# Shorter lags and another order of steps in an attention pipeline, with one copy moved from ScalarE to VectorE

## The chip, the core and the metric

The kernel runs on one core of a Trainium2 chip. The time is device microseconds of one execution, the median of three runs; lower is better. The core has TensorE (PE, with its weight loads as PEld), VectorE (DVE), ScalarE (ACT), GpSimd (POOL) and SyncE (SP), each with a program of its own that it works through in order. They wait for one another by semaphores.

## The reference

Two layers, each an attention times a gated mixture of experts, on 1024 tokens of width 256. The change touches the attention of layer 0 alone, whose core is this:

```
q  = rope(rmsnorm(x @ Wq + bq))            # 16 heads, 128 wide
lk = rope(rmsnorm(x @ Wlk + blk)); lv = x @ Wlv + blv
cs = concat(q @ ck.T * scale masked, q @ sink_k * scale)   # 64 compressed keys and a sink
ctx_c = softmax(cs) @ concat(cv, sink_v)
ls = q @ lk.T * scale, where 0 <= pos_q - pos_k <= 128
ctx_l = softmax(ls) @ lv
out = (0.5 * (ctx_c + ctx_l)) @ Wo + bo
```

Here `ck` and `cv` are keys and values made of blocks of 16 tokens, and each query has two softmaxes, one over its window and one over the compressed keys and the sink.

## The kernel before

The stage works on 16 heads, one after another, each in T = 8 tiles of 128 tokens. The five engines run the same loop: `step(i, p)` is head number i (p is its parity, for double buffers), and inside it t runs over the 8 tiles. A tile goes through these steps, and each later step has a lag, the number of tiles by which it stands behind the projection, plus a whole head, as the norm needs half a head's sums first:

- `project` (PE, L732): q, k and v of one tile, six matmuls into one of two PSUM banks. `bias` (DVE, L812) adds the bias and writes RAW. TensorE's projection of tile t waits for the bias of tile t-2.
- `square` (ACT, L903) and `square_sums` (DVE, L822 to L828): sums of squares of half a head, four tiles. `scale` (POOL, L77 to L82, L980, L987) takes the reciprocal root in small steps, scales q and k and makes the rotated halves SW. `rope` (DVE, L836 and L840) then writes ROT for four tiles.
- `turn` (PE, L741) transposes q and k of a tile; `copy_qk` (ACT, L909) copies them to QKT.
- `scores` (PE, L750, L752, L754): the mask, the window's scores and those of the compressed keys, into one of two PSUM banks. `maxima` (DVE, L846 and L847), `exps` (ACT, L917 and L919, each with the read of its accumulator), `normalise` (DVE: the reciprocal L853, the scales L855 and L856).
- `turn_p` (PE, L761 and L762) transposes the probabilities; `copy_pt` (ACT, L927 and L928) copies them; `values` (PE, L773 and L775) multiplies by the values. `copy_ctx` (ACT, L933) copies four tiles of context, 128x512, from PSUM to BIG.
- Once a head the next head's weights are split into an upper part (`upper_weights`, ACT, L895) and a lower one (`lower_weights`, DVE, L817).

`lagged(i, t, lag)` gives the head and tile that a step with that lag takes in iteration t. What an engine does in an iteration, and in which order, is written out in its `step`, and no scheduler changes it. The first and the last two steps run outside the loop, with the missing heads left out. The lags are set in one line:

```
LAG_TURN, LAG_SCORES, LAG_NORMALISE, LAG_TURN_P, LAG_VALUES = 2, 3, 4, 5, 6
```

After the stage the output projection begins (L1291). The functions that the change touches, with what calls them:

## Time and profile before

| | us |
|---|---|
| median of three runs | 1432.02 (1430.24 to 1433.08) |
| the profiled execution: its own time, its span | 1433.08, 1431.4 |
| busy in the span: PE, DVE, ACT, POOL | 1354.4, 981.3, 682.5, 514.2 |
| granted TensorE clock, mean over the span | 0.99 |
| the changed stage, first weight split (L895) to the next phase's first matmul (L1291) | 252.4 to 650.2 |

The span is the time from the first to the last instruction. Busy time is an average over stages of different kinds, so what a change in one stage is worth has to be read from that stage: which engine has no gaps there, and what the others wait for. A matmul's recorded duration overlaps with that of the next, and so do the records of neighbours on VectorE, so the cost of a step is read from the distance between starts.

### The profile page before, as it was taken

Reading aid. Unit: us, or ns where it says so; the run is one execution under the profiler, and the core shown is the slowest. Engines: PE = TensorE matmul, PEld = TensorE weight load, DVE = VectorE, ACT = ScalarE, POOL = GpSimd, SP = SyncE. Lnnn points to the kernel's source line nnn. Section 1 sums busy time; section 2 is a strip of 40 time slices with the busy share of each in tenths; the row PEclk is TensorE's granted clock in tenths of the full one; section 3 lists DMA queues with packets and bytes.
Section 4 is the critical chain, followed back from the end, with each engine's and each line's share of the span. In section 5 each row is a group of like instructions: output and inputs, shape, how many; then the busy total and the mean of one; then the engine's idle time right before and its main releaser. Section 6 shows DMA issues by size and latency. Waiting matters only on the chain. (4 is left out here: it accounts for less than half of the span.)

```text
span 1431.4 us, 25257 instructions
## 1 busy us (share of the span) xinstructions
PE 1354.4 (95%) x6899; PEld 1032.9 (72%) x6899; DVE 981.3 (69%) x2451; ACT 682.5 (48%) x1810; POOL 514.2 (36%) x1097
## 2 busy tenths in 40 slices
PE   4899999799999999999978999999999999999999
PEld 4678888699999999988856565656555555656577
DVE  5575555699998989981566867676776768676411
ACT  2234333367676767670025453545464555546410
POOL 2142211576767676741111223232213222231130
PEclk9999999999999999999999999999999999999999
DMA  6643430110000100001000020101000010101000
GB/s 197 151 125 108 110 104 0 34 35 20 31 23 26 27 23 28 6 2 46 1 4 18 15 64 9 35 15 33 16 21 19 15 32 15 32 8 53 16 23 22
DMA packets 48759, 55.83 MB, mean 39 GB/s; under 512 B 17721, under 2 KB 43409, under 8 KB 48689
## 3 DMA queue, kind: packets, MB, share of 16 engines
q1 hardware_dynamic: 48688, 55.04, 13.8%
q8 instruction: 26, 0.43, 0.1%
q14 instruction: 45, 0.36, 0.1%
HBM read 53.45 MB, written 1.31 MB: 38 GB/s over the span
## 5 line engine op out<-in xcount | busy, mean ns | idle before, releaser
L1689 ACT ACTIVATE PT<-PS 128x512 f32<-128x512 f32 (+3 forms) x384 | 185.2, 490 | 251.8 <-PE PS L1215 248.6
L1248 PE MATMUL PS<-PT,V 128*65 128x512 f32 (+3 forms) x768 | 290.0, 486 | 7.2 <-DVE BIG L1517 3.7
L1820 POOL TENSOR_SCALAR_AFFINE_SELECT PT<-PT 128x128 f32<-128x128 f32 x256 | 88.4, 352 | 351.3 <-ACT PT L1689 350.6
L1213 PE MATMUL PS<-QH,KHL 128*128 128x512 f32 (+3 forms) x384 | 199.0, 518 | 0.0
L1467 DVE CUSTOM_DVE_ANT_0 PS<-PS,MASKW 128x128 f32<-128x128 f32 (+3 forms) x256 | 126.0, 496 | 93.3 <-PE PS L1229 71.0
L1248 PEld LDWEIGHTS PS<-PT,V 128*65 128x65 f32 x768 | 98.4, 137 | 94.2 <-issue 45.7
L1229 PE MATMUL PS<-KHL,QH 128*128 128x512 f32 (+3 forms) x384 | 137.6, 360 | 9.1 <-DVE MN L1467 6.0
L1215 PE MATMUL PS<-QL,KH 65*128 65x512 f32 (+3 forms) x384 | 133.3, 348 | 0.0
L1808 POOL TENSOR_TENSOR TMP<-RAW,T 128x160 f32<-128x160 f32 x128 | 67.5, 548 | 163.4 <-DVE RAW L1483 99.3
L1471 DVE TENSOR_REDUCE MN<-PS 128x1 f32<-128x512 f32 x128 | 87.5, 684 | 31.5 <-PE PS L1229 31.5
L732 PE MATMUL PS<-WRH,XH 128*128 128x384 f32 x256 | 97.7, 382 | 6.6 <-DVE RAW L812 3.7
L1261 PE MATMUL PS<-WR,XNT 128*128 128x384 f32 x256 | 96.2, 501 | 4.1 <-DVE RAW L1483 3.9
L1213 PEld LDWEIGHTS PS<-QH,KHL 128*128 128x128 f32 x384 | 72.9, 190 | 37.2 <-issue 18.1
L625 DVE TENSOR_TENSOR BIG<-BIG 128x512 f32<-128x512 f32 x48 | 43.0, 895 | 80.6 <-ACT BIG L589 71.3
L1215 PEld LDWEIGHTS PS<-QL,KH 65*128 65x128 f32 x384 | 73.0, 190 | 30.2 <-issue 14.3
L1229 PEld LDWEIGHTS PS<-KHL,QH 128*128 128x128 f32 x384 | 73.5, 192 | 23.8 <-DVE MN L1467 9.7
L1713 ACT ACTIVATE QH<-PS 64x512 fp32r<-64x512 f32 x128 | 75.2, 587 | 32.3 <-PE PS L1284 30.5
L589 ACT ACTIVATE BIG<-PS 128x512 f32<-128x512 f32 x48 | 28.7, 598 | 124.4 <-PE PS L554 124.4
L732 PE MATMUL PS<-WRH,XL 128*128 128x384 f32 x256 | 87.8, 343 | 0.0
L732 PE MATMUL PS<-WRL,XH 128*128 128x384 f32 x256 | 87.7, 343 | 0.0
L812 DVE TENSOR_TENSOR RAW<-PS,BR 128x384 f32<-128x384 f32 x128 | 70.7, 553 | 21.3 <-PE PS L732 19.7
L773 PE MATMUL PS<-PT,RAW 128*128 128x128 f32 x480 | 74.9, 276 | 1.9 <-ACT PT L928 1.9
(243 smaller groups left out, 3347.3 us busy)
## 6 DMA issues: line engine op xcount, KB each, us to landing
WR<-in_w SPq DMA_DIRECT2D x24, 384.0 KB, 3.3
ROWS<-reciprocals SPq DMA_DIRECT2D x32, 256.0 KB, 3.5
BIG<-routing_weights SPq DMA_DIRECT2D x16, 384.0 KB, 5.7
BR<-in_b SPq DMA_DIRECT2D x24, 192.0 KB, 3.1
BIG<-routing_weights SPq DMA_DIRECT2D x16, 256.0 KB, 4.9
BIG<-in_gate_t SPq DMA_DIRECT2D x8, 384.0 KB, 5.9
BIG<-in_up_t SPq DMA_DIRECT2D x8, 384.0 KB, 6.5
BIG<-in_down_t SPq DMA_DIRECT2D x8, 384.0 KB, 7.0
```

The source lines that it names most:

```text
L732: ins = nc.tensor.matmul(PS[:, B_PJ + t % 2, 0:QKV], a[:, k, t * P:(t + 1) * P], w[:, p, k, :], start=(k == 0 and x == 0), stop=(k == KT - ...
L773: nc.tensor.matmul(out, RAW[:, p, t - 1 + a, 2 * HD0:3 * HD0], PT0[:, t % 2, a * P:(a + 1) * P], start=(a == (0 if t else 1)), stop=False)
L1213: nc.tensor.matmul(bank, KHL[:, p, j * P:(j + 1) * P], QH[:, hh, first:first + w], start=True, stop=False)
L1215: ins = nc.tensor.matmul(bank, KH[:, p, j * P:(j + 1) * P], QL[:, hh, first:first + w], start=False, stop=True)
L1229: nc.tensor.matmul(bank, QH[:, hh, t * P:(t + 1) * P], KHL[:, p, first:first + w], start=True, stop=True).then_inc(m_scored, 1)
L1248: ins = nc.tensor.matmul(PS[0:HD1 + 1, B_O, first - half * 512:512], V1[:, p, j, :], PT[:, at:at + w], start=(j == 0), stop=end)
L1261: ins = nc.tensor.matmul(PS[:, bank, 0:QKV], XNT[:, k, t * P:(t + 1) * P], WR1[:, p, k, :], start=(k == 0), stop=(k == KT - 1))
L1467: v.tensor_tensor_reduce(out=bank, in0=bank, in1=MASKW[:, 512 - w:512], scale=-1.0, scalar=-FAR, op0=ALU.add, op1=ALU.min, accum_out=dst). ...
L1471: v.tensor_reduce(dst, bank, AX, ALU.max, negate=True).then_inc(m_reduced, 1)
L1689: nc.scalar.activation(PT[:, at:at + w], PS[:, B_ST + c % 3, 0:w], ACT.Exp).then_inc(expd, 1)
L1713: nc.scalar.activation(QH[rows, slot, b * 512:b * 512 + 512], PS[0:HD1, B_PJ if b else B_T, :], ACT.Copy).then_inc(q_upper, 1)
L1820: g_.affine_select(out=x, in_=x, pattern=[[1, P]], compare_op=ALU.is_ge, fill=zero, base=0, channel_multiplier=-1).then_inc(kept, 1)
```

## The change

The lags become 1 for the turn, 2 for the scores, 4 for the turn of the probabilities and 5 for the values; normalise has a lag of 3, one more than the scores. On each of the three engines the order within an iteration changes, and the copy of the context goes from ScalarE to VectorE. The sizes and the arithmetic stay.

```diff
--- before.py
+++ after.py
@@ -694,7 +694,7 @@
         Q0 = QKT[:, 0, :]
         K0 = QKT[:, 1, :]
 
-        LAG_TURN, LAG_SCORES, LAG_NORMALISE, LAG_TURN_P, LAG_VALUES = 2, 3, 4, 5, 6
+        LAG_TURN, LAG_SCORES, LAG_TURN_P, LAG_VALUES = 1, 2, 4, 5
         B_PJ, B_QK, B_S, B_PT, B_CTX = 0, 2, 3, 5, 6
 
         def lagged(i, t, lag):
@@ -779,18 +779,18 @@
                     for t in range(T):
                         if real(i, H0):
                             project(i, p, t)
+                        h, u = lagged(i, t, LAG_TURN)
+                        if real(h, H0):
+                            turn(h, u)
                         h, u = lagged(i, t, LAG_SCORES)
                         if real(h, H0):
                             scores(h, 1 - p if t >= LAG_SCORES else p, u)
-                        h, u = lagged(i, t, LAG_TURN)
+                        h, u = lagged(i, t, LAG_TURN_P)
                         if real(h, H0):
-                            turn(h, u)
+                            turn_p(h, u)
                         h, u = lagged(i, t, LAG_VALUES)
                         if real(h, H0):
                             values(h, 1 - p if t >= LAG_VALUES else p, u)
-                        h, u = lagged(i, t, LAG_TURN_P)
-                        if real(h, H0):
-                            turn_p(h, u)
                 step(0, 0)
                 step(1, 1)
                 with pe.Fori(2, H0 - 1, 2) as i:
@@ -856,26 +856,33 @@
                     v.tensor_scalar(PB[:, s, 2 * P:WIDTH0], PB[:, s, 2 * P:WIDTH0], RS[:, s, 1:2], 0.5,
                                     ALU.mult, ALU.mult).then_inc(p_ready, 1)
 
+                def copy_ctx(h, f):
+                    dve.wait_ge(ctx_done, T * h + 4 * f + 4)
+                    v.tensor_copy(CTXT[:, h, f * 512:(f + 1) * 512], PS[:, B_CTX + f, :]).then_inc(ctx_copied, 1)
+
                 def step(i, p):
                     for t in range(T):
-                        if t == 1 and real(i - 1, H0):
-                            rope(i - 1, 1 - p, 0)
-                        if t == 5 and real(i - 1, H0):
-                            rope(i - 1, 1 - p, 1)
-                        if t == 4 and real(i, H0):
-                            square_sums(i, p, 0)
-                        if t == 0 and real(i - 1, H0):
-                            square_sums(i - 1, 1 - p, 1)
+                        h, u = lagged(i, t, LAG_SCORES + 1)
+                        if real(h, H0):
+                            normalise(h, u)
                         if real(i, H0):
                             bias(i, p, t)
+                        if t == 0 and real(i - 1, H0):
+                            rope(i - 1, 1 - p, 0)
+                        if t == 4 and real(i - 1, H0):
+                            rope(i - 1, 1 - p, 1)
                         h, u = lagged(i, t, LAG_SCORES)
                         if real(h, H0):
                             maxima(h, u)
-                        h, u = lagged(i, t, LAG_NORMALISE)
-                        if real(h, H0):
-                            normalise(h, u)
-                        if t == 5 and real(i + 1, H0):
+                        h, u = lagged(i, t, LAG_VALUES + 1)
+                        if u % 4 == 3 and real(h, H0):
+                            copy_ctx(h, u // 4)
+                        if t == 4 and real(i, H0):
+                            square_sums(i, p, 0)
+                        if t == 6 and real(i + 1, H0):
                             lower_weights(i + 1, 1 - p)
+                        if t == 0 and real(i - 1, H0):
+                            square_sums(i - 1, 1 - p, 1)
                 lower_weights(0, 0)
                 step(0, 0)
                 step(1, 1)
@@ -928,31 +935,23 @@
                     nc.scalar.activation(PT0[0:C0 + 1, s, 2 * P:3 * P], PS[0:C0 + 1, B_PT, 2 * P:3 * P],
                                          ACT.Copy).then_inc(pt_ready, 1)
 
-                def copy_ctx(h, f):
-                    act.wait_ge(ctx_done, T * h + 4 * f + 4)
-                    nc.scalar.activation(CTXT[:, bass.ds(h, 1), f * 512:(f + 1) * 512],
-                                         PS[:, B_CTX + f, :].unsqueeze(1), ACT.Copy).then_inc(ctx_copied, 1)
-
                 def step(i, p):
                     for t in range(T):
-                        h, u = lagged(i, t, LAG_VALUES + 1)
-                        if u % 4 == 3 and real(h, H0):
-                            copy_ctx(h, u // 4)
-                        if t == 3 and real(i, H0):
-                            square(i, p, 0)
-                        if t == 7 and real(i, H0):
-                            square(i, p, 1)
                         h, u = lagged(i, t, LAG_TURN)
                         if real(h, H0):
                             copy_qk(h, u)
+                        h, u = lagged(i, t, LAG_SCORES)
+                        if real(h, H0):
+                            exps(h, u)
                         h, u = lagged(i, t, LAG_TURN_P)
                         if real(h, H0):
                             copy_pt(h, u)
+                        if t == 3 and real(i, H0):
+                            square(i, p, 0)
                         if t == 4 and real(i + 1, H0):
                             upper_weights(i + 1, 1 - p)
-                        h, u = lagged(i, t, LAG_SCORES)
-                        if real(h, H0):
-                            exps(h, u)
+                        if t == 7 and real(i, H0):
+                            square(i, p, 1)
                 upper_weights(0, 0)
                 step(0, 0)
                 step(1, 1)
```

In the orders below the names are those of the tiles that an instruction reads and writes: RAW is the projected tile, MX the maxima, LS and RS the sums and their reciprocals, PB the probabilities, ROT the rotated q and k, QKT their transposes, PT the transposed probabilities, PS the PSUM banks, BIG the context. What an instruction waits for stands in brackets; rows of registers (REGISTER_ALU, ISA) only prepare a wait or an address. In the changed kernel ScalarE's lines stand 7 further down.

VectorE in the steady loop, the iterations t = 1 and 2 before (from the bias on):

```order
L812 TENSOR_TENSOR RAW<-PS,BR 128x384 [waits projected0]
L845 REGISTER_ALU
L846 TENSOR_REDUCE MX<-PS 128x1 [waits scored0]
L847 TENSOR_REDUCE MX<-PS 128x1
L853 RECIPROCAL RS<-LS 128x2 [waits expd0]
L855 TENSOR_SCALAR PB<-PB,RS 128x256 [waits recip0_link]
L856 TENSOR_SCALAR PB<-PB,RS 128x65
L811 REGISTER_ALU [waits ctx_done0]
L812 TENSOR_TENSOR RAW<-PS,BR 128x384 [waits projected0]
L845 REGISTER_ALU
L846 TENSOR_REDUCE MX<-PS 128x1 [waits scored0]
L847 TENSOR_REDUCE MX<-PS 128x1
```

and the same iterations in the changed kernel:

```order
L812 TENSOR_TENSOR RAW<-PS,BR 128x384 [waits projected0]
L845 REGISTER_ALU
L846 TENSOR_REDUCE MX<-PS 128x1 [waits scored0]
L847 TENSOR_REDUCE MX<-PS 128x1
L861 ISA [waits ctx_done0]
L861 COPY BIG<-PS 128x512
L853 RECIPROCAL RS<-LS 128x2 [waits expd0]
L855 TENSOR_SCALAR PB<-PB,RS 128x256 [waits recip0_link]
L856 TENSOR_SCALAR PB<-PB,RS 128x65
L811 REGISTER_ALU [waits ctx_done0]
L812 TENSOR_TENSOR RAW<-PS,BR 128x384 [waits projected0]
```

The rows read much alike. Before, the reciprocal after the maxima is that of the tile before (lag 4 beside lag 3, in one iteration); now it opens the next iteration and is that of the same tile whose maxima stand above it (lag 3 beside lag 2, an iteration later). The copy of the context (L861) is new here.

VectorE in the changed kernel, iteration t = 4 from behind its bias (L812) to the reciprocal that opens t = 5:

```order
L836 TENSOR_TENSOR ROT<-RAW,TAB 128x1024 [waits turned0,swapped0]
L840 TENSOR_TENSOR ROT<-ROT,SW 128x8x64 [waits rope0_link]
L845 REGISTER_ALU
L846 TENSOR_REDUCE MX<-PS 128x1 [waits scored0]
L847 TENSOR_REDUCE MX<-PS 128x1
L821 ISA
L822 TENSOR_REDUCE NRM<-TMP 128x8 [waits squared0]
L824 ISA
L825 TENSOR_SCALAR NRM<-NRM 128x8 [waits sum0_link]
L827 REGISTER_ALU
L828 TENSOR_SCALAR NRM<-NRM 128x8 [waits sum0_link]
L853 RECIPROCAL RS<-LS 128x2 [waits expd0]
```

The rope now follows the bias, and the sum of squares follows the maxima. Before, the sum of squares opened the iteration t = 4, ahead of the bias, and the rope opened the iteration t = 5.

TensorE, one iteration of the loop behind the projection, before:

```order
L750 MATMUL PS<-MASKS,IDB 128x321
L752 MATMUL PS<-QKT 128x128
L754 MATMUL PS<-CK,QKT 128x65
L741 MATMUL PS<-ID,ROT 128x128 x2
L773 MATMUL PS<-PT,RAW 128x128 x2
L775 MATMUL PS<-PT,CV 128x128
L761 MATMUL PS<-ID,PB 128x128 x2
L762 MATMUL PS<-ID,PB 65x128
```

and in the changed kernel:

```order
L741 MATMUL PS<-ID,ROT 128x128 x2
L750 MATMUL PS<-MASKS,IDB 128x321
L752 MATMUL PS<-QKT 128x256
L754 MATMUL PS<-CK,QKT 128x65
L761 MATMUL PS<-ID,PB 128x128 x2
L762 MATMUL PS<-ID,PB 65x128
L773 MATMUL PS<-PT,RAW 128x128 x2
L775 MATMUL PS<-PT,CV 128x128
```

The turn of q and k moved ahead of the scores and the turn of the probabilities ahead of the values; the matmuls are the same.

## Rows read from the trace of the kernel before

**Rows 1.** One line's instructions, L817, heads 2 to 14: ns min/median/max, first and last start.
```profile
L817 DVE TENSOR_TENSOR WRL<-WR,WRH x13: 947/951/953, 307.5 to 592.1; 128x768 fp32r<-128x768 f32 x13
```

**Rows 2.** Twelve heads: us; busy PE, PEld, DVE, ACT, POOL; clock; DMA.
```profile
307.46:592.07 284.61, 284.61 (x2077) 264.63 (x2077) 260.63 (x710) 201.66 (x757) 200.58 (x468) 1.00 0.09 25
```

**Rows 3.** Waits in those heads: who waited for whom, us, times, longest.
```profile
DVE RAW L812 <- PE PS L732: 10.7, 24, 0.7
...
DVE MX L846 <- PE PS L754: 4.3, 23, 0.2
```

**Rows 4.** Order of time, VectorE: start us, us, engine, line, operation.
```profile
443.25 1.22 DVE L822 TENSOR_REDUCE NRM<-TMP 128x8 f32<-128x1024 f32 x1
...
444.80 0.56 DVE L812 TENSOR_TENSOR RAW<-PS,BR 128x384 f32<-128x384 f32 x1
445.28 0.41 DVE L846 TENSOR_REDUCE MX<-PS 128x1 f32<-128x256 f32 x1
445.61 0.21 DVE L847 TENSOR_REDUCE MX<-PS 128x1 f32<-128x65 f32 x1
445.74 0.15 DVE L853 RECIPROCAL RS<-LS 128x2 f32<-128x2 f32 x1
445.93 0.35 DVE L855 TENSOR_SCALAR PB<-PB,RS 128x256 f32<-128x256 f32 x1
446.20 0.25 DVE L856 TENSOR_SCALAR PB<-PB,RS 128x65 f32<-128x65 f32 x1
446.36 1.22 DVE L836 TENSOR_TENSOR ROT<-RAW,TAB 128x1024 f32<-128x1024 f32 x1
447.62 0.69 DVE L840 TENSOR_TENSOR ROT<-ROT,SW 128x512 f32<-128x512 f32 x1
448.23 0.55 DVE L812 TENSOR_TENSOR RAW<-PS,BR 128x384 f32<-128x384 f32 x1
```

**Rows 5.** Order of time, VectorE and then ScalarE, head 0.
```profile
286.06 0.21 DVE L847 TENSOR_REDUCE MX<-PS 128x1 f32<-128x65 f32 x1
...
286.31 0.47 ACT L917 ACTIVATE PB<-PS,MX 128x256 f32<-128x256 f32 x1 [0.65 <-DVE MX L847]
...
286.97 0.20 ACT L919 ACTIVATION_READ_ACCUMULATOR PB<-PS,MX 128x1 f32 x1
```

**Rows 6.** Groups by line, VectorE, twelve heads: count, busy us, mean ns, idle before.
```profile
L855 DVE TENSOR_SCALAR PB<-PB,RS 128x256 f32<-128x256 f32 x96 | 38.9, 405 | 3.4
L856 DVE TENSOR_SCALAR PB<-PB,RS 128x65 f32<-128x65 f32 x97 | 36.9, 381 | 0.0
```

**Rows 7.** Order of time, a scale on VectorE beside GpSimd.
```profile
428.31 1.03 DVE L856 TENSOR_SCALAR PB<-PB,RS 128x65 f32<-128x65 f32 x1
...
427.14 2.15 POOL L980 TENSOR_TENSOR RAW<-RAW,NRM 128x512 f32<-128x512 f32 x2
```

**Rows 8.** One line's instructions, L642 (before this stage).
```profile
L642 DVE COPY G<-PS x2: 691/691/691, 249.7 to 251.1; 128x512 f32<-128x512 f32 x2
```

**Rows 9.** Order of time, GpSimd, a first pass.
```profile
263.82 0.20 POOL L77 TENSOR_TENSOR NRM<-NRM,NC 128x8 f32<-128x8 f32 x1 [11.23 <-DVE NRM L828]
...
268.19 2.04 POOL L980 TENSOR_TENSOR RAW<-RAW,NRM 128x512 f32<-128x512 f32 x2
270.31 1.69 POOL L987 TENSOR_TENSOR SW<-RAW,TAB 128x128 f32<-128x128 f32 x4
```

**Rows 10.** Lines L836 and L1291, and three of the ropes in order of time.
```profile
L836 DVE TENSOR_TENSOR ROT<-RAW,TAB x32: 1215/1218/1226, 272.0 to 631.8; 128x1024 f32<-128x1024 f32 x32
...
280.98 1.22 DVE L836 TENSOR_TENSOR ROT<-RAW,TAB 128x1024 f32<-128x1024 f32 x1
...
292.94 1.22 DVE L836 TENSOR_TENSOR ROT<-RAW,TAB 128x1024 f32<-128x1024 f32 x1
...
623.48 1.22 DVE L836 TENSOR_TENSOR ROT<-RAW,TAB 128x1024 f32<-128x1024 f32 x1
...
L1291 PE MATMUL PS<-WO,BIG x256: 379/379/634, 650.2 to 713.0; 128*128 128x256 f32 x128
```

## The prediction

> **What bounds the kernel now.** I read first the busy time over one stretch of the stage that the change touches, then who waited for whom there, then the order of time on the engine that waits.
>
> The stage is layer 0's attention, about 252 to 650 us. Its steady part is regular: the split of the weights (L817) starts 13 times between 307.5 and 592.1 [rows 1], so one head takes 284.6 / 12 = 23.72 us. In those 12 heads TensorE is busy for all of 284.61 us, at a granted clock of 1.00, VectorE for 260.63, ScalarE for 201.66 and GpSimd for 200.58 [rows 2]. VectorE waits there for TensorE, 10.7 us before the bias and 4.3 us before the maxima [rows 3]; TensorE, busy throughout, waits for nobody. So TensorE sets the 23.72 us, and VectorE has a little air: 24.0 us of 284.6, 2.0 us a head.
>
> That air exists because of one detail of the order. After the maxima of tile u VectorE normalises tile u-1, whose exponentials ScalarE finished long before: the reciprocal starts 0.13 us after the second maximum does (445.61 to 445.74) [rows 4].
>
> **The change, part by part.**
>
> *TensorE, the same 21 or fewer instructions a tile in another order.* No work is added. A neighbour can cost where a weight load isn't covered by the matmul before it, or save where it is covered now. Weight loads are busy for 264.63 us of the 284.61 [rows 2], so some 20 us over 96 tiles, 0.2 us a tile, is the most that such joints hold: bounds of 1.7 us a head either way. I take zero, as the loads already run beside nearly everything. It decides only if TensorE stays the bound.
>
> *VectorE, the order.* Normalise now stands at the head of an iteration and takes the tile whose maxima ended the one before. Between the maxima of tile u and the reciprocal of tile u lies only what ends the iteration, so the chain maxima, exponentials on ScalarE, reciprocal is in series. Its length: second maximum starts 286.06, ScalarE starts at 286.31 (0.04 us after it ends), the second accumulator read starts at 286.97 and takes 0.20, so the exponentials end at 287.17 [rows 5], 1.11 us after the second maximum's start; with 0.04 us for the way back, as on the way there, 1.15 us. Before it is 0.13. So a tile that has nothing behind its maxima gains a wait of 1.02 us. ScalarE is free for it: it was busy 201.66 / 96 = 2.1 us a tile [rows 2], the context's copy included, and the exponentials now stand ahead of the copy of the probabilities.
>
> Now VectorE's chain for one head, start to start, all from the same stretch [rows 4]. Reciprocal to first scale 0.19, to second scale 0.27, to the next instruction 0.16, bias to maxima 0.48, first to second maximum 0.33: 1.43. A plain tile is 1.43 + 1.15 = 2.58. The iterations t = 0 and 4 hold the rope (1.26 + 0.61 = 1.87) and behind the maxima the sum of squares (443.25 to 444.80, 1.55, after 0.13): 1.43 + 1.87 + 0.13 + 1.55 = 4.98, and their wait is hidden by the sum of squares (1.68 over 1.15). The split of the weights (0.95 [rows 1]) at t = 6 and the copy of the context at t = 1 and 5 stand in the 1.02 us of wait and add nothing. One head: 2 x 4.98 + 6 x 2.58 = 25.4 us, over TensorE's 23.72.
>
> *VectorE beside GpSimd.* The two scales have a mean of 405 and 381 ns [rows 6], against 0.35 and 0.25 us undisturbed [rows 4]; one took 1.03 us [rows 7] where GpSimd ran its long products. Over 96 tiles that is (0.05 + 0.13) x 96 / 12 = 1.45 us a head. Before, TensorE's slack hid it; now it lies on the chain. The long products last as long as before, so I take the same 1.45; the bounds are 0 (they fall into the new waits) and 2.9 (twice as many meetings). That makes 26.8 us a head.
>
> The Trainium skill, "SBUF — State Buffer", section "Who interferes with whom", says that a VectorE instruction with two SBUF inputs also contends with a GpSimd one that reads SBUF and that the one that started first blocks the other. The split of the weights is of that kind, and behind the maxima of t = 6 it comes about when GpSimd's long products begin; before, it never lengthened (947 to 953 ns [rows 1]). By the rule it could, as an estimate from the order of time above, lose up to 0.7 us a head, 10 us in all (1494); by the row nothing, which is what the sum uses.
>
> *The context's copy, ScalarE to VectorE.* VectorE's copy of 128x512 from PSUM takes 0.69 us [rows 8], twice a head. Its wait is for values finished an iteration earlier, so it fits into the 1.02 us: nothing. Uncovered it would be 2 x 0.61 (0.69 less the 0.08 by which neighbours overlap [rows 4]) = 1.22 us a head.
>
> The Trainium skill, "Perfetto Trace Analysis", section "Optimizing Scalar/DVE Operations", advises moving work to ScalarE if VectorE is saturated; this edit goes the other way. The rows so far show 0.69 us and no wait that it would lengthen; if the rule decides here, the third case below is the time.
>
> *GpSimd.* Its pass from the sums to the rotated halves runs 263.82 to 272.00 [rows 9], with the hop before it about 8.4 us. Between the sum of squares and the next rope VectorE needs three tiles and a bias, about 9 us, so the rope need not wait in the steady part. It would from a pass of 9 us on.
>
> *Fill and drain.* The sum of squares of a head's second half now stands behind the rope of its first half, where before it stood ahead of it. The first rope stays at 272.0 [rows 10], as GpSimd's first pass sets it. The second followed 8.95 us later (280.98); now rope 1.87 + sum 1.45 + GpSimd 8.4 = 11.7, that is 2.8 more; up to the third (292.94) 0.2 more: +3.0. In the drain the same two ropes were 631.8 - 623.48 = 8.3 apart; now 3.8 + 8.4 = 12.2: +3.9. After the last rope 18.4 us remained (650.2 is the next phase's first matmul); one iteration's lag less and a ScalarE without the copy may save a microsecond or two, five tiles with waits cost as much: zero.
>
> *The sum.* From the rope at 292.94 to that at 623.48 lie 14 heads, 330.5 us. With 26.8 they are 375.2: +44.7. With +3.0 and +3.9 it is +51.6 on the profiled execution's 1433.1 us (span 1431.4): 1484.7. That execution is 1.1 us above the median, so 1484 against the 1432.0 shown.
>
> **The rivals.**
>
> *No meetings with GpSimd.* If the scales fall into stretches where GpSimd does its short steps, the chain is 25.4: 14 x 25.4 - 330.5 + 6.9 = 32.0, 1464. For it: the waits move the scales; against: GpSimd's long products cover 3.8 us of each half head (268.19 to 272.00 [rows 9]), and a tile's scales come every 2.6 us.
>
> *The copy is not hidden.* 14 x 1.22 = 17 more, 1501. For it: VectorE is the busiest engine after TensorE. Against: its data are ready and the reciprocal behind it is waiting anyway. It decides if the copy starts later than 0.4 us after the maxima.
>
> *Not slower.* The stage stays with TensorE at 23.72 us because the new waits fall into VectorE's air. Without any wait for exponentials VectorE's chain is 8 x (1.43 + 0.13) + 2 x (1.87 + 1.55) + 0.86 for the split + 1.22 + 1.45 = 22.9, so it holds as long as a tile's wait stays under 0.8 / 6 = 0.14 us. Then the drain's last tile, no longer behind two copies on ScalarE, saves 1 to 2 us: about 1430. Against it stand the 1.11 us [rows 5], a dependence that no order on ScalarE shortens.
>
> **How the numbers follow.** Forecast 0.74: 1484, with its own range of 1466 to 1500. No meetings 0.12: 1464. Copy not hidden 0.08: 1501. Not slower 0.06: 1430. Leaving out the last, and with the bounds of the meetings (0 gives 1464, 2.9 gives 1504) cut a little at the top, the range is 1460 to 1500. A difference of 0.2%, about 3 us, is what a measurement here tells from none. Slower 0.94; the last case splits into 0.03 within 0.2% and 0.03 faster.
>
> **What would show it.** Right: the starts of L817 stand 26 to 28 us apart; the waits have a row of the reciprocal (L853) for the exponentials, on six tiles of eight, of 0.4 to 1 us; TensorE shows idle time, first of all before the turn of the probabilities or the scores; the copy (L861) lies between the second maximum and a reciprocal that waits all the same; the scales keep means near 400 ns. Wrong: spacing of 23.7 us (the wait was hidden), a rope (L836) that waits for GpSimd (its pass is the bound), or a granted clock below 1.00 in the stage.

## The result, and the profile after

The changed kernel takes 1492.18 us (median of four runs, 1491.62 to 1493.12) beside 1432.55 us of the kernel before (four runs now): 1.042 times as long (95% interval 1.040 to 1.044). The prediction said 1484, with a range of 1460 to 1500. The profiled execution took 1487.22 us.

The span and the busy times of the changed kernel, from the head of its page:

```profile
span 1485.5 us, 25181 instructions
...
PE 1369.3 (92%) x6899; PEld 1045.8 (70%) x6899; DVE 1004.5 (68%) x2483; ACT 660.3 (44%) x1778; POOL 467.2 (31%) x1097
```

The instruction counts of TensorE and GpSimd are those of before; VectorE has 32 more, the copies, and ScalarE 32 fewer. So the 54 us are not new work.

The starts of L817 in the stage are the first place to look, as for [rows 1]. One line's instructions in the changed kernel, heads 2 to 13 (ns min/median/max, first and last start in us):

```profile
L817 DVE TENSOR_TENSOR WRL<-WR,WRH x12: 1536/1541/1541, 316.8 to 616.6; 128x768 fp32r<-128x768 f32 x12
```

Eleven heads lie between the first and the last: (616.6 - 316.8) / 11 = 27.25 us, where 23.72 stood before. And the instruction itself, which never left 947 to 953 ns before [rows 1], takes 1.54 us: this the sum had at zero.

Twelve heads of the changed kernel, answering to [rows 2] (us; busy PE, PEld, DVE, ACT, POOL; clock; DMA share; GB/s):

```profile
316.78:643.85 327.07, 299.71 (x2079) 277.33 (x2078) 278.63 (x734) 184.57 (x732) 163.66 (x469) 1.00 0.07 22
```

TensorE, which had no gap, is idle for 27.4 of 327.07 us. The clock is 1.00 as before. No engine is full now; so what binds has to be read from the waits. Who waited for whom in the same twelve heads (us, times, longest), answering to [rows 3]:

```profile
ACT PB L924 <- DVE MX L847: 141.5, 96, 2.1
...
DVE RS L853 <- ACT PB L926: 42.6, 60, 1.0
PEld PS L761 <- issue: 26.1, 54, 0.8
PE PS L761 <- ACT PT L935: 19.1, 42, 0.7
...
PE PS L741 <- DVE ROT L840: 5.7, 18, 0.5
```

VectorE's waits for TensorE are gone. In their place the reciprocal (L853) waits for the exponentials (L926), 60 times in 12 heads, five tiles of eight; and TensorE waits before the turn of the probabilities for the copy of those of the tile before (L935), and before the turn of q and k for the rope. VectorE's order of time, one head (start us, us, engine, line; the bracket is the idle time before, and who ended it), answering to [rows 4]:

```profile
437.08 0.21 DVE L847 TENSOR_REDUCE MX<-PS 128x1 f32<-128x65 f32 x1
437.21 0.68 DVE L861 COPY BIG<-PS 128x512 f32 x1
438.22 0.17 DVE L853 RECIPROCAL RS<-LS 128x2 f32<-128x2 f32 x1 [0.33 <-ACT PB L926]
...
439.65 0.22 DVE L847 TENSOR_REDUCE MX<-PS 128x1 f32<-128x65 f32 x1
440.88 0.17 DVE L853 RECIPROCAL RS<-LS 128x2 f32<-128x2 f32 x1 [1.00 <-ACT PB L926]
...
452.91 0.21 DVE L847 TENSOR_REDUCE MX<-PS 128x1 f32<-128x65 f32 x1
453.05 1.54 DVE L817 TENSOR_TENSOR WRL<-WR,WRH 128x768 fp32r<-128x768 f32 x1
454.51 0.15 DVE L853 RECIPROCAL RS<-LS 128x2 f32<-128x2 f32 x1
454.70 0.94 DVE L855 TENSOR_SCALAR PB<-PB,RS 128x256 f32<-128x256 f32 x1
```

With the copy between them, second maximum to reciprocal is 437.08 to 438.22, 1.14 us, and a wait of 0.33 is left. Without it the tile shown takes 1.23 us, with a wait of 1.00. Over the twelve heads both kinds of tile take 1.14 us in most cases and 1.22 in the others (with the copy 19 and 5 times, without it 25 and 11): the copy lies in the wait. Where the split stands there, the distance is 1.60 us, and no wait is left. What ran on GpSimd at that moment:

```profile
452.74 2.75 POOL L979 TENSOR_TENSOR RAW<-RAW,NRM 128x512 f32<-128x512 f32 x2
```

GpSimd's pair of long products began 0.31 us ahead of the split, and both got longer: the pair takes 2.04 us in other places, the split 0.95. The groups of VectorE in the twelve heads (count, busy us, mean ns, idle before), answering to [rows 6]:

```profile
L855 DVE TENSOR_SCALAR PB<-PB,RS 128x256 f32<-128x256 f32 x96 | 43.9, 457 | 3.4
L856 DVE TENSOR_SCALAR PB<-PB,RS 128x65 f32<-128x65 f32 x96 | 30.5, 318 | 0.0
```

Three of the first ropes and the last two, in order of time, answering to [rows 10]:

```profile
269.12 1.22 DVE L836 TENSOR_TENSOR ROT<-RAW,TAB 128x1024 f32<-128x1024 f32 x1 [4.44 <-POOL SW L986]
281.41 1.22 DVE L836 TENSOR_TENSOR ROT<-RAW,TAB 128x1024 f32<-128x1024 f32 x1
295.38 1.22 DVE L836 TENSOR_TENSOR ROT<-RAW,TAB 128x1024 f32<-128x1024 f32 x1
...
675.87 1.22 DVE L836 TENSOR_TENSOR ROT<-RAW,TAB 128x1024 f32<-128x1024 f32 x1
687.79 1.22 DVE L836 TENSOR_TENSOR ROT<-RAW,TAB 128x1024 f32<-128x1024 f32 x1
```

The stage's first instruction on ScalarE (the upper split of the weights) and the next phase's first matmul, each as one line's instructions:

```profile
L902 ACT ACTIVATE WRH<-WR x16: 829/845/851, 249.5 to 639.4; 128x768 fp32r<-128x768 f32 x16
...
L1290 PE MATMUL PS<-WO,BIG x256: 379/379/454, 706.6 to 767.8; 128*128 128x256 f32 x128
```

The stage lasts from 249.5 to 706.6, 457.1 us, where it lasted 397.8: 59.3 more. It divides into the fill up to the third rope (45.9 for 40.5: +5.4), the middle between the third and the last but one (380.5 for 330.5: +50.0) and the rest (30.7 for 26.7: +4.0; each a tenth off by rounding). 1432.55 + 59.3 is 1491.9, 0.3 under the median measured. The two profiled executions differ by 54.1 only, as what lies outside the stage was 5.2 us shorter in this one.

### The profile page after: what moved, and what is told of

It reads as the page before. It is cut to its first block and busy times, and to the rows that moved or that the text cites. A ratio compares the mean times of both kernels' runs of the same rounds, so it can differ in the third digit from the quotient of the medians.

```text
span 1485.5 us, 25181 instructions
## 1 busy us (share of the span) xinstructions
PE 1369.3 (92%) x6899; PEld 1045.8 (70%) x6899; DVE 1004.5 (68%) x2483; ACT 660.3 (44%) x1778; POOL 467.2 (31%) x1097
## 5 line engine op out<-in xcount | busy, mean ns | idle before, releaser
L924 ACT ACTIVATE PB<-PS,MX 128x256 f32<-128x256 f32 x128 | 60.8, 475 | 183.7 <-DVE MX L847 183.7
L1712 ACT ACTIVATE QH<-PS 64x512 fp32r<-64x512 f32 x128 | 75.2, 587 | 32.5 <-PE PS L1283 30.7
L761 PE MATMUL PS<-ID,PB 128*128 128x128 f32 x240 | 49.9, 284 | 30.4 <-ACT PT L935 28.3
```

The costliest lines, as they stand in the source:

```text
L1712: nc.scalar.activation(QH[rows, slot, b * 512:b * 512 + 512], PS[0:HD1, B_PJ if b else B_T, :], ACT.Copy).then_inc(q_upper, 1)
```

## The experiments

The theory after the result: the reciprocal's wait sets the pace, stretched by the meetings with GpSimd, the copy is hidden in it, and TensorE's order does nothing. A head is the steady distance of L817's starts over ten heads of the profiled execution. Waits are told for 320 to 600 us. Each ratio (95% interval) is to runs of the kernel before taken beside that kernel.

| kernel | us (range) | ratio to before | us a head |
|---|---|---|---|
| before | 1432.55 (1430.24 to 1435.01) | 1 | 23.72 |
| changed | 1492.18 (1491.62 to 1493.12) | 1.040 to 1.044 | 27.26 |
| e1 normalise behind maxima | 1469.19 (1468.15 to 1470.33) | 1.023 to 1.027 | 25.86 |
| e2 normalise behind bias | 1484.98 (1484.46 to 1485.77) | 1.035 to 1.038 | 26.91 |
| e3 copy back on ScalarE | 1490.3 (1485.36 to 1492.67) | 1.037 to 1.042 | 27.27 |
| e4 split in t = 5 | 1484.21 (1481.81 to 1486.31) | 1.034 to 1.038 | 26.90 |
| e5 e1, copy of P first | 1459.5 (1457.62 to 1462.75) | 1.018 to 1.022 | 25.19 |
| e6 copy of P first alone | 1489.04 (1487.76 to 1493.02) | 1.039 to 1.043 | 27.25 |
| e7 before, TensorE's new order | 1428.98 (1423.85 to 1431.06) | 0.996 to 0.998 | 23.59 |
| e8 no long products | 1459.91 (1457.93 to 1461.25) | 1.018 to 1.022 | 25.64 |
| e9 e5, sums behind the rope | 1474.93 (1473.22 to 1476.17) | 1.028 to 1.033 | 26.49 |
| e10 e9, copy on ScalarE | 1475.64 (1473.99 to 1476.57) | 1.029 to 1.033 | 26.50 |
| e11 before, copy on VectorE | 1430.64 (1426.93 to 1436.47) | 0.998 to 1.002 | 23.72 |
| e12 e5, ropes a tile later | 1444.11 (1443.78 to 1445.91) | 1.006 to 1.009 | 24.64 |

**e1: the wait taken away.** On VectorE normalise moves behind the maxima of the next tile, as it stood before the change.

```diff
                     for t in range(T):
-                        h, u = lagged(i, t, LAG_SCORES + 1)
-                        if real(h, H0):
-                            normalise(h, u)
                         if real(i, H0):
                             bias(i, p, t)
...
                             maxima(h, u)
+                        h, u = lagged(i, t, LAG_SCORES + 1)
+                        if real(h, H0):
+                            normalise(h, u)
```

> The changed kernel with one call moved: normalise stands behind the maxima of its iteration, as before the change, with its lag of 3 kept; lags, TensorE's and ScalarE's order and the copy on VectorE stay as changed. Theory (the new wait of the reciprocal for the exponentials of the tile just measured): VectorE's chain without that wait is about 22.9 us a head, under TensorE's 23.72, so a head takes 23.7 to 24.0 us, the reciprocal waits for less than 5 us in the whole stage, and the time is 1434 to 1444 us (what is over 1432 is fill and drain). Rival (VectorE's load is the loss: the copy, the meetings with GpSimd, or TensorE's new order): the head stays above 26 us and the time above 1475 us.

Measured: 1469.2, 25.86 a head; both expectations missed. The reciprocal's wait for the exponentials has no row any more, and the head is shorter, so the wait did hold the 27.26; but only 1.40 of the 3.54 us came back. A part of the 1.40 can be the split's, which takes 0.94 us again in e1 (e4 below gives 0.36 for that alone). The waits of e1:

```profile
DVE RAW L812 <- PE PS L732: 18.4, 31, 1.0
PE PS L761 <- ACT PT L935: 15.8, 38, 0.7
```

TensorE still waits at the turn of the probabilities, and VectorE's bias waits for TensorE behind it. The next theory is a second loop under the first, which e5 tests: on ScalarE the copy of the probabilities (L934, L935) stands behind the exponentials, these wait for maxima on VectorE, and one bank holds the turned probabilities, so that the next turn waits for the copy.

**e2: half the way back.** Normalise stands behind the bias instead of ahead of it, so the bias and the work of TensorE that it releases no longer wait with the reciprocal.

```diff
                     for t in range(T):
+                        if real(i, H0):
+                            bias(i, p, t)
                         h, u = lagged(i, t, LAG_SCORES + 1)
                         if real(h, H0):
                             normalise(h, u)
-                        if real(i, H0):
-                            bias(i, p, t)
```

> The changed kernel with normalise moved behind the bias, ahead of rope and maxima: the bias (0.47 us, start to start) then stands in the wait for the exponentials. Theory: a plain tile falls from 2.57 to 1.42 - 0.47 + 1.15 = 2.1 us on VectorE, the rope tiles stay at 5.0, a head is 22.6 plus 1.4 to 2.0 of meetings with GpSimd, 24.0 to 24.6 us; time 1446 to 1460 us. Rival (VectorE's load is the loss, not the wait): no instruction is taken away, so the head stays at 27.2 us and the time at 1492 us.

Measured: 1485.0, 26.91 a head; both expectations missed, the rival by less. The reciprocal's wait is gone here too, but hardly any time with it. The waits of e2:

```profile
DVE RAW L812 <- PE PS L732: 40.6, 41, 1.7
...
PE PS L761 <- ACT PT L935: 17.2, 36, 0.7
```

VectorE now stops at the bias, for a TensorE that waits for the copy of the probabilities. By the order of the programs this is the second loop of e1 again, entered at another instruction; e2 with ScalarE's other order was not run.

**e3: the copy back on ScalarE**, at the head of its iteration as before; the rest as changed. The lines taken out are VectorE's, those put in are ScalarE's.

```diff
                             maxima(h, u)
-                        h, u = lagged(i, t, LAG_VALUES + 1)
-                        if u % 4 == 3 and real(h, H0):
-                            copy_ctx(h, u // 4)
...
+                        h, u = lagged(i, t, LAG_VALUES + 1)
+                        if u % 4 == 3 and real(h, H0):
+                            copy_ctx(h, u // 4)
                         h, u = lagged(i, t, LAG_TURN)
```

> The changed kernel with the copy of the context back on ScalarE at the head of the iteration, all else as changed. Theory (the copy lies inside the wait for the exponentials): the reciprocal's wait grows by what the copy took, a head stays at 27.2 us, and the time is 1489 to 1495 us. Rival (the copy adds to VectorE, 1.22 us a head): 26.0 us a head, 1475 us.

Measured: 1490.3, 27.27 a head: the same as the changed kernel. The waits of e3:

```profile
DVE RS L853 <- ACT PB L919: 48.6, 51, 1.0
```

That is 48.6 / 280 x 27.27 = 4.73 us of wait a head, where the changed kernel has 42.6 / 12 = 3.55. The 1.18 us between them are the two copies at 0.6 us each, start to start: they lay in the wait.

**e4: the split away from GpSimd's products.** It moves from t = 6 to t = 5, and the copy, which stood there, one tile later.

```diff
-                        h, u = lagged(i, t, LAG_VALUES + 1)
+                        h, u = lagged(i, t, LAG_VALUES + 2)
                         if u % 4 == 3 and real(h, H0):
                             copy_ctx(h, u // 4)
...
-                        if t == 6 and real(i + 1, H0):
+                        if t == 5 and real(i + 1, H0):
                             lower_weights(i + 1, 1 - p)
```

> The changed kernel with two places swapped on VectorE: the split of the weights (L817) at the end of iteration t = 5, the copies of the context at t = 2 and 6. Theory (the split met GpSimd's long products: 1.54 us instead of 0.95, which is 1.59 - 1.15 = 0.44 us more than the wait covers): at t = 5 GpSimd is in its short steps, the split is back at 0.95 us and a head takes 26.7 to 26.9 instead of 27.26 us; time 1484 to 1488 us against 1492. Rival (its length has another cause, or the meeting only moves to the scales): 27.2 us a head, 1492 us.

Measured: 1484.2, 26.90 a head. The group of the split in e4:

```profile
L817 DVE TENSOR_TENSOR WRL<-WR,WRH 128x768 fp32r<-128x768 f32 x10 | 9.5, 951 | 0.0
```

It is at its 951 ns again, and a head is 0.36 us shorter, as expected. This is the size of what the sum left out.

**e8: no meetings with the long products.** GpSimd's long products (L979 and L986) are left out, so q and k stay unscaled and the rope adds zeros; its short steps and all waits stay.

```diff
-                    x = RAW[:, p, tt, 0:256].rearrange("p t (a d) -> p a t d", a=2)
-                    for a in range(2):
-                        ins = g.tensor_tensor(x[:, a], x[:, a], r.rearrange("p (a t) -> p a t", a=2)[:, a, :]
-                                              .unsqueeze(2).to_broadcast([P, 4, HD0]), ALU.mult)
-                    link(ins)
+                    link(g.tensor_tensor(NRM[:, 1, f, :], r, NC[:, 0, :], ALU.mult))
                     ge(pool, roped, n)
-                    sw = SW[:].rearrange("p (t a d) -> p t a d", t=4, a=2)
-                    for a in range(2):
-                        for b in range(2):
-                            ins = g.tensor_tensor(sw[:, :, a, 32 * b:32 * b + 32],
-                                                  x[:, a, :, 32 * (1 - b):32 * (1 - b) + 32],
-                                                  S0T[:, tt, a * ROPE0 + 32 * b:a * ROPE0 + 32 * b + 32], ALU.mult)
+                    ins = g.tensor_tensor(NRM[:, 3, f, :], r, NC[:, 0, :], ALU.mult)
                     ins.then_inc(swapped, 1)
...
+                g.memset(SW[:], 0.0)
```

> The changed kernel without GpSimd's long products (the scaling of q and k and the rotated halves, L979 and L986, are left out; short ones keep the semaphores), so that nothing of GpSimd meets VectorE's scales and split. Theory: VectorE's chain without meetings, 25.4 to 25.8 us a head, scales at 355 and 250 ns and the split at 0.95 us; GpSimd's pass is 3.7 us shorter, which fill and drain get too: 1456 to 1470 us. Rival (the scales are long for another reason): 27 us a head, above 1480 us.

Measured: 1459.9, 25.64 a head. The groups of VectorE in e8:

```profile
L855 DVE TENSOR_SCALAR PB<-PB,RS 128x256 f32<-128x256 f32 x87 | 30.8, 354 | 3.1
L856 DVE TENSOR_SCALAR PB<-PB,RS 128x65 f32<-128x65 f32 x87 | 21.8, 250 | 0.0
...
L853 DVE RECIPROCAL RS<-LS 128x2 f32<-128x2 f32 x87 | 14.3, 164 | 40.2 <-ACT PB L926 39.4
L817 DVE TENSOR_TENSOR WRL<-WR,WRH 128x768 fp32r<-128x768 f32 x11 | 10.4, 950 | 0.0
```

Both scales and the split are at their undisturbed length, the reciprocal waits as long as ever, and a head takes 25.64, where the prediction's chain without meetings said 25.4. So the chain and the meetings are two terms that add, as the sum had them, but not to the last tenth: by their own sizes the meetings come to 1.40 (scales, below) and 0.36 to 0.44 (split), some 1.8 us a head, and leaving the products out gave 1.62.

**e5 and e6: the second loop.** On ScalarE the copy of the probabilities goes ahead of the exponentials; e5 adds this to e1, e6 to the changed kernel alone.

```diff
                             copy_qk(h, u)
-                        h, u = lagged(i, t, LAG_SCORES)
-                        if real(h, H0):
-                            exps(h, u)
                         h, u = lagged(i, t, LAG_TURN_P)
                         if real(h, H0):
                             copy_pt(h, u)
+                        h, u = lagged(i, t, LAG_SCORES)
+                        if real(h, H0):
+                            exps(h, u)
```

> e1 (normalise behind the maxima) with a second call moved: on ScalarE the copy of the probabilities stands ahead of the exponentials again, as before the change. e1 left 25.9 us a head, with TensorE idle in front of the turn of the probabilities until ScalarE's copy (L935). New theory (a second loop: ScalarE's copy of the probabilities is queued behind exponentials that wait for maxima, those wait for the rope, and TensorE's next turn waits for the copy): with it gone nothing new stands in series, a head takes 23.7 to 24.0 us and the time is 1432 to 1444 us. Rival (the rest of the loss is the earlier turn, scores and rope, or the load on VectorE): the head stays at 25.5 us or more and the time at 1463 us or more.

> The changed kernel with only ScalarE's order put back: the copy of the probabilities ahead of the exponentials. Theory (two loops side by side, the longer sets the time, and VectorE's reciprocal is the longer): the head stays at 27.2 us or a little more, time 1488 to 1500 us, TensorE's wait for the copy is gone and its wait for the normalised tile takes its place. Rival (the costs of the two loops add): 1.4 us or more a head are saved, time below 1475 us.

Measured: e5 1459.5, 25.19 a head, between the theory and its rival, so both missed, and 0.67 less than e1; e6 1489.0, 27.25, as expected for loops that lie side by side. In e6 TensorE's wait at L761 is gone, without any gain. The waits of e6:

```profile
DVE RS L853 <- ACT PB L926: 36.4, 51, 1.0
PE PS L741 <- DVE ROT L840: 34.1, 21, 2.0
```

TensorE waits as before for the same slow VectorE, only at another place, the turn of q and k behind the rope, and not at the normalised tile as e6's theory had it. In e5, where neither loop is left, a third comes up. The waits of e5:

```profile
DVE ROT L836 <- POOL SW L986: 8.9, 11, 0.9
DVE RAW L812 <- PE PS L732: 6.3, 17, 0.6
PE PS L741 <- DVE ROT L840: 6.1, 12, 0.6
```

Once a head the rope waits 0.8 us for GpSimd's pass, which starts later since the change, as the sum of squares stands at the end of its iteration. Which rope waits says more. One head of e5, VectorE and then GpSimd:

```profile
439.45 0.94 DVE L817 TENSOR_TENSOR WRL<-WR,WRH 128x768 fp32r<-128x768 f32 x1
...
444.20 1.23 DVE L836 TENSOR_TENSOR ROT<-RAW,TAB 128x1024 f32<-128x1024 f32 x1 [0.86 <-POOL SW L986]
...
439.56 2.73 POOL L979 TENSOR_TENSOR RAW<-RAW,NRM 128x512 f32<-128x512 f32 x2
```

In e5 the split begins 0.11 us ahead of GpSimd's pair. The split keeps its 0.94 us, and the pair takes 2.73 us for 2.04. The rope behind this half waits in every head (0.75 to 0.86 us); that behind the other half, where the split is not, waits 0 to 0.14. So some 0.7 us of the third wait is the meeting of split and products again, with GpSimd as the one that is held up. e5 with the split at another place was not run.

**e9 and e10: the third loop, a first try.** e9 is e5 with the sum of squares ahead of the maxima, right behind the rope; e10 has the copy of the context on ScalarE besides (as in e3).

```diff
                         if t == 4 and real(i - 1, H0):
                             rope(i - 1, 1 - p, 1)
+                        if t == 4 and real(i, H0):
+                            square_sums(i, p, 0)
+                        if t == 0 and real(i - 1, H0):
+                            square_sums(i - 1, 1 - p, 1)
...
-                        if t == 4 and real(i, H0):
-                            square_sums(i, p, 0)
...
-                        if t == 0 and real(i - 1, H0):
-                            square_sums(i - 1, 1 - p, 1)
```

> The order of e5 (maxima ahead of the tile before's normalising, copy of P turned ahead of the exponentials), with the sum of squares moved from the end of its iteration to the place between rope and maxima; nothing is left out. Theory (GpSimd's pass is the third loop): in e5 VectorE's rope waits 0.77 to 0.86 us for GpSimd's last product once a head, and the pass begins when the sum of squares is done; put 1.1 us earlier, that wait goes, and a head falls from 25.2 to 24.2 to 24.6 us, 1444 to 1451 us. Rival (what holds e5 is the turn of q and k one tile behind the rope, TensorE's 0.5 us waits at L741): the head stays at 25.0 or more, 1456 us or more, and the waits at L741 grow.

> e9 with the copy of the sums of values back on ScalarE, at the head of its iteration as before the change; nothing is left out. Theory (with the three waits gone VectorE itself is nearly full: by e5's rows about 23.4 us of work a head, 1.2 of it the two copies, which hide under no wait any more): a head falls by 0.4 to 0.8 us against e9, to 23.6 to 24.0, 1432 to 1443 us. Rival (VectorE's work is not what holds e9, and the copy on ScalarE delays the exponentials): no gain over e9, 24.2 or more, 1444 us or more.

Measured: 1474.9 and 1475.6, 26.5 a head for both: worse than e5 by 1.3 us a head, so the theories of both missed. The waits of e9:

```profile
ACT PB L924 <- DVE MX L847: 57.2, 21, 2.9
...
PEld PS L761 <- DVE PB L856: 28.8, 21, 1.4
PE PS L761 <- DVE PB L856: 25.9, 21, 1.3
```

The rope's wait for GpSimd has no row any more, which proves little at this pace, as the changed kernel has none either. Rope and sum, some 3.4 us, now stand ahead of maxima and normalise, and TensorE waits 1.2 to 1.3 us twice a head for the scaled probabilities (L856). e9's rival had the size but not the place: the waits at L741 are gone. e10 goes with its rival and says that VectorE's amount of work isn't the matter: its busy time in the stretch falls from 247.11 to 235.10 us, and a head stays at 26.5.

**e12: the third loop by another way.** In e5 the rope and every step behind it come one tile later; GpSimd gets that tile, and nothing on VectorE changes places with maxima or normalise.

```diff
-        LAG_TURN, LAG_SCORES, LAG_TURN_P, LAG_VALUES = 1, 2, 4, 5
+        LAG_TURN, LAG_SCORES, LAG_TURN_P, LAG_VALUES = 2, 3, 5, 6
...
-                        if t == 0 and real(i - 1, H0):
+                        if t == 1 and real(i - 1, H0):
                             rope(i - 1, 1 - p, 0)
-                        if t == 4 and real(i - 1, H0):
+                        if t == 5 and real(i - 1, H0):
                             rope(i - 1, 1 - p, 1)
```

> The order of e5, in which rope, turn of q and k, scores, turn of P and values come one tile later than in e5, all by the same tile; the sum of squares stays where it is, so GpSimd's pass has a tile (about 3 us) more before the rope, and the distance from rope to turn and every other distance stays as in e5. Nothing is left out. Theory (in e5 GpSimd's pass was the third loop, and e9 fell only because it put rope and sum ahead of the normalising): the 0.77 to 0.86 us waits of the rope for GpSimd go, no other comes in their place, and a head falls from 25.2 to 23.7 to 24.4 us; the fill is a tile longer (about 3 us), so 1439 to 1451 us. Rival (the distance from rope to turn, or VectorE's work behind maxima, holds e5): the head stays at 25.0 or more, 1458 us or more.

Measured: 1444.1 (as expected), 24.64 a head (0.2 over what was expected). The groups of VectorE in e12:

```profile
L836 DVE TENSOR_TENSOR ROT<-RAW,TAB 128x1024 f32<-128x1024 f32 x23 | 28.4, 1236 | 0.0
...
L817 DVE TENSOR_TENSOR WRL<-WR,WRH 128x768 fp32r<-128x768 f32 x11 | 17.5, 1592 | 0.0
```

The rope waits for nothing now (0.0), which bears the third loop out, as the wait went while the head became shorter. 0.9 us a head over the kernel before remain. Two things stand in the rows: the split, which moved against GpSimd's products, is back to 1.59 us, 0.64 more than undisturbed, and TensorE waits for the rope. The waits of e12:

```profile
DVE RAW L812 <- PE PS L732: 10.8, 24, 0.7
...
PE PS L741 <- DVE ROT L840: 4.0, 17, 0.3
```

TensorE's starts say where it loses time against e7 below, which has the same order on TensorE at 23.59 a head: the last matmul of a projection to the first turn behind it takes 0.18 us there on every tile, and in e12 0.52 and 0.58 on the two tiles that come first behind a rope. That is 0.75 of the 1.05 us between the two kernels. Ahead of the longer of the two VectorE had itself waited for TensorE at the bias, so the split isn't behind that one. How the rest divides was not tried, and stays open.

**e7 and e11: parts of the change alone, in the kernel before.** e7 takes only TensorE's new order (turn of q and k ahead of the scores, turn of the probabilities ahead of the values), with the old lags, as the diff shows; e11 only the copy on VectorE, with the lines that e3 takes out there. In e11 the copy stands behind the maxima and ahead of normalise, and not behind normalise as its expectation says.

```diff
-                        h, u = lagged(i, t, LAG_SCORES)
-                        if real(h, H0):
-                            scores(h, 1 - p if t >= LAG_SCORES else p, u)
...
-                        h, u = lagged(i, t, LAG_VALUES)
+                        h, u = lagged(i, t, LAG_SCORES)
                         if real(h, H0):
-                            values(h, 1 - p if t >= LAG_VALUES else p, u)
+                            scores(h, 1 - p if t >= LAG_SCORES else p, u)
...
+                        h, u = lagged(i, t, LAG_VALUES)
+                        if real(h, H0):
+                            values(h, 1 - p if t >= LAG_VALUES else p, u)
```

> The kernel before with TensorE's order of the change (turn, scores, turn of the probabilities, values), its own lags, VectorE and ScalarE as before. Theory (the new order costs TensorE nothing; the prediction's term is zero, bounds 1.7 us a head): 23.6 to 23.8 us a head, 1429 to 1434 us. Rival (new neighbours leave weight loads uncovered): 24 to 25.4 us a head, 1437 to 1456 us.

> The kernel before, with one part of the change alone: the copy of the sums of values on VectorE, behind normalise, ahead of the split. Theory (in the order before, TensorE binds at 23.7 us a head, and VectorE has room: about 22.2 us of work and 1.2 more stay under it): 23.7 to 23.9 a head, 1430 to 1437 us. Rival (the prediction's second, a copy that is not hidden): 1.2 us a head more, 24.9, about 1449 us.

Measured: e7 1428.98 over ten runs, 0.9969 of before (0.9955 to 0.9982), 23.59 a head: a part of the change that helps where TensorE binds, and the fastest kernel of the study. e11 1430.64, no difference. The stretch 320 to 600 us, of e7:

```profile
320.00:600.00 280.00, 280.00 (x2055) 271.28 (x2054) 255.55 (x702) 197.95 (x749) 197.61 (x464) 1.00 0.08 23
```

and of e11:

```profile
320.00:600.00 280.00, 280.00 (x2047) 260.42 (x2046) 262.75 (x723) 187.71 (x719) 196.93 (x459) 1.00 0.08 23
```

TensorE is busy throughout in both. In e11 VectorE has the copies too and still 17 us of air: there the copy is hidden by TensorE, in the changed kernel by the wait.

## Why the prediction was right or wrong

**The bound and the new series: right.** TensorE bound before, and e7 shows it: shorten TensorE's work a little and the head follows. The series maxima, exponentials, reciprocal measured 1.14 us on most tiles and 1.22 on the others, for 1.15 predicted; the whole chain without meetings is 25.64 (e8) for 25.4. The waits lie on five tiles of eight and not six, as the lengthened split fills that of t = 6.

**The meetings of the scales: right in size.** Means of 457 and 318 ns are (0.107 + 0.068) x 8 = 1.40 us a head over the undisturbed lengths, for 1.45 predicted. That they now cost time is shown by e8: without them, and without the split's, a head is 1.62 us shorter. One slip of addition lies here: 25.44 and 1.45 are 26.9 a head and not 26.8, some 1.3 us in all.

**The split of the weights: the term that failed.** It stood at zero on the strength of [rows 1]. Behind the maxima of t = 6 it meets GpSimd's long products and takes 1.54 us; undisturbed, 0.87 us start to start and 0.15 of wait would have made 1.02 of what now is 1.46: 0.44 us a head, and e4 gave 0.36 back by moving it. The Trainium skill, "SBUF — State Buffer", section "Who interferes with whom", had said that such a pair contends, that what started first holds the port and that the other blocks; the trace agrees: GpSimd began 0.31 us earlier, and the split took 0.59 us longer. The estimate by that rule, 1494, was nearer to the 1492 measured than the sum that took the row, in part by luck: it had 0.7 us a head for the split, where 0.36 to 0.44 was measured, and the fill made up for the rest. The row itself was read too far. In the kernel before the two met as well, in the other order (VectorE, then GpSimd):

```profile
449.78 0.95 DVE L817 TENSOR_TENSOR WRL<-WR,WRH 128x768 fp32r<-128x768 f32 x1
...
449.56 0.20 POOL L81 TENSOR_TENSOR NRM<-NRM,NC 128x8 f32<-128x8 f32 x1
449.84 0.95 POOL L82 TENSOR_TENSOR NRM<-NRM 128x8 f32<-128x8 f32 x1
```

There the split began 0.06 us ahead and kept its 0.95 us, and GpSimd's short step took 0.95 us for the 0.20 of the one before it. So the split was steady because it came first, not because it was alone. The change put a GpSimd product ahead of it.

**The copy: right.** e3 shows it under the wait (1.18 us of it), e11 under TensorE. The advice of the Trainium skill, "Perfetto Trace Analysis", section "Optimizing Scalar/DVE Operations", to take work off a full VectorE, didn't decide here, as VectorE was waiting (42.6 of 327.07 us at the reciprocal), not full.

**TensorE's order: the mean of its bounds was off.** Zero was taken; e7 shows 0.13 us a head gained when TensorE binds. In the changed kernel it doesn't bind, so nothing of that appears.

**Fill, middle and drain.** Fill +5.4 for 3.0: the first rope to the second is 12.29 us for 11.7, the second to the third 13.97 for 12.2. The step took GpSimd's pass as what these ropes wait for. In the changed kernel only the first rope waits for GpSimd (4.44 us); VectorE's own tiles with their waits set the others, about half a head at the new pace (13.6). Drain +4.0 for 3.9: the last two ropes are 11.92 apart for 12.2, again without a wait for GpSimd, and 0.4 more came behind the last one, so that the drain's sum came out so close is luck. Middle +50.0 for 44.7: 14 heads at 0.36 to 0.44 for the split, 5.0 to 6.2, are about the difference.

**GpSimd.** Its pass holds up no rope in the steady part, as predicted. But that was so only because the first loop was slow. In e5, at 25.2 us a head, the rope waits for it once a head.

**The rival "not slower".** Its condition, a tile's wait under 0.14 us, was not met, so the case didn't arise. But its price was wrong, and the forecast rested on the same picture: that VectorE's chain with this one wait was all that stood over TensorE's 23.72. e1 took the wait away, and 25.86 us remained. The copy of the probabilities behind the exponentials (e1 to e5: 0.67) and GpSimd's pass, begun late and held up by the split (e5 to e12: 0.55), each hold a loop of their own. They cost the forecast nothing, as loops side by side don't add: e6 opened the second alone and gained nothing.

## What to carry to other kernels

When an order is written so that a result is awaited right behind what it depends on, the whole round trip over the other engine enters the waiting engine's pace, however idle that other engine is; find it by the distance between start and start, and look for two or three such loops, since only the slowest shows as a wait that matters. When an instruction is moved, its duration must be read from the place it moves to: what runs on the neighbour there, and which of the two starts first, counts, not how steady it was where it stood. A large change that is slower can still contain a part that is faster: try each part alone in the old order.

## What the runs showed of the hardware

VectorE's 128x768 subtraction of two SBUF tiles took 0.96 us alone (the stage's first one). In the steady heads it took 1.54 to 1.59 us when a long GpSimd product on SBUF had begun 0.26 to 0.32 us ahead of it (changed kernel, e3, e6, e12), and 0.94 us when it began itself 0.1 to 0.2 us ahead of the product (e1, e2, e5). Then the product was the longer one, 1.64 to 1.74 us for 1.04. A short step of GpSimd that began 0.06 us behind the subtraction took 0.95 us for 0.20 (kernel before).

The same matmuls of TensorE in another order took 0.13 us a head less (e7). By the distance from start to start, medians over 320 to 600 us, the mask's matmul (bf16, 321 columns) to the first matmul of the scores went from 0.148 to 0.136 us, and one turn of q and k to the next from 0.115 to 0.108; every other pair that both orders have stayed within 0.003 us. Over 8 tiles these two make 0.15 us.
